# The state-space phase of a hybrid network: one recurrence instruction a step, B rows spread by DMA, products three steps ahead

**Profile.** One profiled execution on the slowest core, in us unless ns is written; L12 is line 12 of the kernel. 1 busy time (PEld: TensorE's weight loads), 2 busy tenths in 40 slices (PEclk: granted clock), 3 DMA queues, 4 the chain that ended last, 5 costly groups with the idle time before them and its releaser, 6 DMA issues. The chain is left out here.

```text
span 12513.5 us, 160298 instructions
## 1 busy us (share of the span) xinstructions
PE 10024.5 (80%) x58762; PEld 5266.2 (42%) x58762; DVE 7778.4 (62%) x8750; ACT 6272.2 (50%) x10676; POOL 5958.8 (48%) x5001
## 2 busy tenths in 40 slices
PE   6787777877787777755547999999999999789997
PEld 2332333333332322344445555555555555433334
DVE  3888888888888888744444555544455554354432
ACT  3655565556655555411114666666666665323333
POOL 3777777777777777655562322322232321001110
PEclk8999999999999999978878999999999999889988
DMA  0000000000000000065540000000000000300003
GB/s 29 7 1 0 3 8 6 1 2 7 7 1 1 7 0 1 5 168 153 153 139 36 1 4 1 4 4 1 4 4 1 4 1 9 117 2 1 1 1 124
DMA packets 148704, 319.86 MB, mean 26 GB/s; under 512 B 15239, under 2 KB 69615, under 8 KB 145624
## 3 DMA queue, kind: packets, MB, share of 16 engines
q0 software_dynamic: 51840, 169.91, 4.6%
q1 hardware_dynamic: 93592, 135.19, 3.3%
q10 hardware_dynamic: 2496, 4.49, 0.1%
HBM read 270.73 MB, written 38.54 MB: 25 GB/s over the span
## 5 line engine op out<-in xcount | busy, mean ns | idle before, releaser
L813 POOL TENSOR_TENSOR a_dBu<-a_du,a_Bs 128x960 f32<-128x960 f32 (+1 forms) x1280 | 2737.8, 2139 | 153.7 <-ACT a_Bs L748 147.3
L618 DVE TENSOR_TENSOR_SCAN a_H<-a_pA,a_carry,a_dBu 128x480 f32<-128x480 f32 (+1 forms) x2048 | 2325.1, 1177 | 261.3 <-POOL a_dBu L813 238.8
L403 PE MATMUL a_pY<-a_hC,cst 128*128 128x480 f32 (+1 forms) x5120 | 2348.4, 583 | 11.2 <-ACT a_Y L768 9.6
L758 ACT ACTIVATE a_pA<-a_delta,a_al 128x480 f32<-128x480 f32 (+1 forms) x2560 | 1634.7, 648 | 1157.9 <-DVE a_H L618 1146.0
L629 DVE TENSOR_TENSOR a_hC<-a_H,a_pC 128x960 f32<-128x960 f32 (+1 forms) x1280 | 1426.6, 1115 | 298.0 <-PE a_pC L403 142.6
L403 PEld LDWEIGHTS a_pY<-a_hC,cst 128*128 128x128 f32 x5120 | 1025.4, 202 | 626.8 <-issue 493.4
L403 PE MATMUL a_pC<-a_stk,a_sel 96*128 96x480 bf16 (+1 forms) x1280 | 486.1, 380 | 997.4 <-DVE a_hC L629 995.6
L748 ACT ACTIVATE a_Bs<-a_pB 128x480 f32<-128x480 f32 (+1 forms) x1280 | 698.1, 545 | 666.6 <-POOL a_dBu L813 415.1
L922 POOL DMA_INDIRECT b_gath<-b_tab,b_idx x648 | 729.5, 1126 | 498.8 <-PE b_pS L973 270.1
L973 PE MATMUL b_pS<-cst,b_gath 128*128 128x128 f32 x2592 | 425.2, 342 | 583.8 <-DVE b_gath L1051 583.8
L2238 POOL TENSOR_TENSOR c_KF<-c_KF,c_dg 128x1056 f32<-128x1056 f32 x192 | 384.5, 2003 | 1050.4 <-DVE c_MX L2007 1049.2
(11 more groups left out here) (420 smaller groups left out, 19100.8 us busy)
## 6 DMA issues: line engine op xcount, KB each, us to landing
d_W<-in_d_w SPq DMA_DIRECT2D x32, 1024.0 KB, 7.3
f_W<-in_f_w SPq DMA_DIRECT2D x32, 1024.0 KB, 7.7
b_tab<-b_TT SPq DMA_DIRECT2D x32, 576.0 KB, 11.9
b_gath<-b_tab,b_idx POOLq DMA_INDIRECT x648, 3.6
a_szi<-a_sz SPq DMA_DIRECT2D x36, 256.0 KB, 3.1
a_sz<-a_zb SPq DMA_DIRECT2D x16, 480.0 KB, 3.0
c_W<-in_c_W SPq DMA_DIRECT2D x8, 947.5 KB, 4.8
X<-in_x SPq DMA_DIRECT2D x4, 1152.0 KB, 9.2
```

The lines of the kernel that those rows point to most:

```text
L403: return pe.matmul(out, lhsT, rhs, start=start, stop=stop, skip_group_check=True)
L618: v.tensor_tensor_scan(H[:, g % 2, h, 0:z][:, way], pA[:, h, 0:z][:, way], dBu[:, g % 3, h, 0:z][:, way], 0.0 if u % 5 == 0 else carry[:, ...
L758: s.activation(pA[:, h, 0:size(g)], delta[:, u % 2, h, 0:size(g)], ACT.Exp, scale=al[:, o + 2 * d, h, n:n + 1]).then_inc(S(kind), 1)
L813: g.tensor_tensor(dBu[:, i % 3, :, 0:z], du[:, u % 2, :, 0:z], Bs[:, i % 2, 0:z].unsqueeze(1).broadcast_to([128, 2, z]), ALU.mult).then_in ...
```

**Timings so far.**

| what | value |
|---|---|
| time, median of 3 runs | 12566.65 us (12557.41 to 12574.52) |
| profiled execution | 12515.33 us, span 12513.5 us |
| first scan begins | 223.25 us after the span's start |
| loop over the 1280 steps ends | about 5263 us |
| phase ends | about 5344 us |
| mean granted TensorE clock | 0.926 of full speed |
| VectorE busy in the span | 7778.4 us (62%) |

**Computes.**

```
x = layernorm(X); xi, z = split(in_proj(x))        # 2 x 256 channels
xc = silu(depthwise_conv3x3(xi))
for each of 4 directions (row-wise, column-wise, and both reversed):
    dt, B, C = split(x_proj(xc))                    # 8 + 16 + 16 rows
    delta = softplus(dt_proj(dt))
    for t:  h = h * exp(delta_t * A) + (delta_t * xc_t) * B_t     # 16 states a channel
            y_t = sum over the 16 states of h * C_t
    out += y + D * xc
X = X + out_proj(layernorm(out) * silu(z))
```

**Modification.** It edits `layer0` alone (the function `experts` is also moved within the file, word for word).

- **Recurrence.** `pA` has three banks. A step's factors for the two halves lie end to end across the border of two adjoining banks (0 and 1 in even steps, 1 and 2 in odd ones), with one column before each half. `H` and `dBu` have the same layout, 2 x 480 + 2 columns. The factor of the extra column is zero, and `dBu` holds the carried state there, so that one scan of 962 columns does both halves. `joined` on GpSimd puts the state there; `carry` is copied on ScalarE.
- **B by DMA.** `b_spread`, `pB` and the copy L748 are gone. `fb` takes the whole projection, `b_store` writes its 16 B rows to DRAM once a unit, and `b_load` reads two rows into all 128 partitions, into one of three buffers, once every two steps.
- **Order.** `dbu` runs three steps ahead (four buffers); `hc`, `c_spread` and `add` of a step come one step later, behind the next step's `scan`. `proj` moves on once a step and is finished at step 11.
- **Softplus.** The two roundings of L787 move to ScalarE as two instructions (`sp_more`, `sp_round`), and `sp` has one buffer.
- **Entry and exit.** The first scan waits for the maps of two chunks; the rest of the first `front` goes into the first units, two background moves a step. Before each unit, background jobs are put until the chunks that the next unit reads are in the order. The last batch's passes are in another order, and its `back` pieces are put as soon as their part of Y is out, from the last five units on.

```diff
--- before.py
+++ after.py
...
-    Bs = ph.sb("Bs", [128, 2, CS])
-    dBu = ph.sb("dBu", [128, 3, 2, CS])
-    H = ph.sb("H", [128, 2, 2, CS])
+    NB, ND, AHEAD = 3, 4, 3
+    Bs = ph.sb("Bs", [128, NB, 2, CS])
+    dBu = ph.sb("dBu", [128, ND, 2 * CS + 2])
+    H = ph.sb("H", [128, 2, 2 * CS + 2])
...
+    pA = ph.ps("pA", [128, 3, 512])
...
+    pAf = pA[:, :, :].rearrange("p k c -> p (k c)")
+
+    def span(t, g):
+
+        t = t[:, 0:2 * size(g) + 2]
+        return t[:, ::-1] if units[g // N][2] else t
+
+    def factors(g):
+        at = 512 * (g % 2 + 1) - size(g) - 1
+        return span(pAf[:, at:at + 2 * size(g) + 2], g)
...
+    banks, freed, bank = [((), k) for k in range(8)], {}, {}
...
             k = 9 * b + c
+            while ("y_out", (y_last(k),)) not in ph.rank:
+                yield
...
         yield from take("px", u)
+        ph.put("b_store", u)
...
-    drain(front(0))
-    drain(proj(0))
-    G = NU * N
+    def first_maps():
+        yield from norm(0, 0)
+        yield from both(norm(0, 1), gate(0, 0))
+        yield from both(convs(0, 0), gate(0, 1))
+        yield from proj(0)
+
+    def rest_of_front():
+        yield from norm(0, 2)
+        yield from convs(0, 1)
+        yield from gate(0, 2)
+        yield from norm(0, 3)
+        yield from convs(0, 2)
+        yield from gate(0, 3)
...
+        yield from convs(0, 4)
+        yield from gate(0, 4)
...
+    def ready_for(u):
+
+        b, o, d, ck = units[u]
+        last = 4 if o or ck == 4 else ck
+        return all(("si_out", ("conv", b, h, last)) in ph.rank for h in range(2))
+
+    drain(first_maps())
...
+    banks[:] = [(signals, k) for signals, k in banks if k < 2]
+    for p in range(NB):
+        ph.put("b_load", p)
...
+    todo = [rest_of_front()]
+    nxt = iter(())
+    for g in range(G):
+        u, n = divmod(g, N)
+        if n == 0:
+            b = u // UB
+            if u % UB == 0:
+                todo += ([back(b - 1)] if b else []) + ([front(b + 1)] if b + 1 < B else [])
+            if u == NU - 5:
+                todo.append(back(B - 1))
+            if u + 1 < NU:
+                while not ready_for(u + 1):
+                    further()
+            nxt = proj(u + 1) if u + 1 < NU else iter(())
+        ph.put("scan", g)
+        put_at("exp", g + 1)
+        ph.put("carry", g)
+        put_at("c_spread", g - 1)
+        put_at("add", g - 2)
+        put_at("hc", g - 1)
+        put_at("dbu", g + AHEAD)
+        if n == 1 and u:
+            ph.put("y_out", u - 1)
+        if n == 9:
+            ph.put("inject", u)
+        if (g + AHEAD) % 2:
+            p = (g + AHEAD) // 2 + NB
+            if p < G // 2:
+                while ("b_store", (2 * p // N,)) not in ph.rank:
+                    next(nxt)
+                    further()
+                ph.put("b_load", p)
+        while n == N - AHEAD - 2 and next(nxt, "end") != "end":
+            further()
+        next(nxt, None)
+        for _ in range(2 if u < 4 else 1):
+            further()
+    ph.put("c_spread", G - 1)
+    ph.put("add", G - 2)
+    ph.put("hc", G - 1)
     ph.put("add", G - 1)
     ph.put("y_out", NU - 1)
-    drain(back(B - 1))
+    while todo:
+        further()
...
+                elif kind == "b_store":
+                    u = key[0]
+                    z = CHUNK[units[u][3]][1]
+                    sy.wait_ge(S("dts"), u + 1)
+                    sy.dma_start(b_rows[u, :, 0:z], fb[0:N, 0:z]).then_inc(S("b_stored"), 16)
...
+                    if p >= NB:
+                        sy.wait_ge(S("dbu"), 2 * (p - NB) + 2)
+                    z = size(2 * p)
+                    sy.dma_start(Bs[:, p % NB, :, 0:z], b_rows[u, n:n + 2, 0:z].unsqueeze(0).broadcast_to([128, 2, z])
+                                 ).then_inc(S(f"b_loaded{p % NB}"), 16)
...
@@ -484,6 +594,7 @@
                     p = taken("px", key)[0:96, 0:z]
                     if kind == "px_mid":
                         pe.wait_ge(S("px_high"), u + 1)
+                        pe.wait_ge(S("dts"), u + 1)
                         mm(p, nsel[0:32, :], stk[0:32, u % 2, 0:z], False, True).then_inc(S("px_less1"), 1)
...
-                elif kind == "b_spread":
+                elif kind == "c_spread":
...
-                        pe.wait_ge(S("b_copy"), g)
-                    mm(pB[:, 0:size(g)], sel[:, n:n + 1].broadcast_to([96, 128]), stk[:, u % 2, 0:size(g)]
-                       ).then_inc(S(kind), 1)
...
                         pe.wait_ge(S("hc"), g)
...
                 elif kind == "scan":
                     g = key[0]
-                    u, n = divmod(g, N)
-                    z, d = size(g), units[u][2]
-                    way = slice(None, None, -1) if d else slice(None)
                     v.wait_ge(S("dbu"), g + 1)
-                    if u % 5:
-                        v.wait_ge(S("carry"), g - N + 1)
+                    v.wait_ge(S("joined"), g + 1)
+                    v.wait_ge(S("exp"), 2 * g + 2)
                     if g >= 2:
                         v.wait_ge(S("carry"), g - 1)
                         v.wait_ge(S("hc"), g - 1)
-                    for h in range(2):
-                        v.wait_ge(S("exp"), 2 * g + h + 1)
-                        v.tensor_tensor_scan(H[:, g % 2, h, 0:z][:, way], pA[:, h, 0:z][:, way],
-                                             dBu[:, g % 3, h, 0:z][:, way],
-                                             0.0 if u % 5 == 0 else carry[:, h, n:n + 1], ALU.mult,
-                                             ALU.add).then_inc(S(kind), 1)
+                    v.tensor_tensor_scan(span(H[:, g % 2, :], g), factors(g), span(dBu[:, g % ND, :], g),
...
+                    v.wait_ge(S("scan"), g + 1)
...
                     if u >= 2:
                         s.wait_ge(S("c_spread"), N * (u - 1))
-                        s.wait_ge(S("b_spread"), N * (u - 1))
                     s.activation(stk[0:32, u % 2, 0:z], p[0:32, 0:z], ACT.Copy).then_inc(S("px_high"), 1)
                     if u:
                         s.wait_ge(S("dt"), 2 * u)
-                    s.activation(fb[96:104, 0:z], p[96:104, 0:z], ACT.Copy).then_inc(S("dts"), 1)
+                        s.wait_ge(S("b_stored"), 16 * u)
+                    s.activation(fb[0:104, 0:z], p[0:104, 0:z], ACT.Copy).then_inc(S("dts"), 1)
...
-                    if u:
-                        s.wait_ge(S("sp_rest"), k - 1)
-                    s.activation(sp[:, h, 0, 0:z], taken(kind, key)[:, 0:z], ACT.Abs).then_inc(S("sp_abs"), 1)
+                    if k:
+                        s.wait_ge(S("sp_rest"), k)
...
-                    s.activation(sp[:, h, 0, 0:z], sp[:, h, 0, 0:z], ACT.Exp, scale=-1.0).then_inc(S(kind), 1)
+                    s.activation(sp[:, 0, 0:z], sp[:, 0, 0:z], ACT.Exp, scale=-1.0).then_inc(S(kind), 1)
+                    s.wait_ge(S("sp_exp"), k + 1)
+                    if k:
+                        s.wait_ge(S("delta"), k)
+                    s.activation(sp[:, 1, 0:z], sp[:, 0, 0:z], ACT.Identity, bias=K["one"]).then_inc(S("sp_more"), 1)
...
-                    s.wait_ge(S("sp_exp"), k + 1)
+                    s.wait_ge(S("sp_more"), k + 1)
+                    s.activation(sp[:, 1, 0:z], sp[:, 1, 0:z], ACT.Identity, bias=less1[:, :]).then_inc(S("sp_round"), 1)
...
-                elif kind == "b_spread":
-                    g = key[0]
-                    s.wait_ge(S("b_spread"), g + 1)
-                    if g >= 2:
-                        s.wait_ge(S("dbu"), g - 1)
-                    s.activation(Bs[:, g % 2, 0:size(g)], pB[:, 0:size(g)], ACT.Copy).then_inc(S("b_copy"), 1)
+                    s.activation(delta[:, u % 2, h, 0:z], sp[:, 0, 0:z], ACT.Ln, bias=K["one"]).then_inc(S(kind), 1)
...
-                    for h in range(2):
-                        if g:
-                            s.wait_ge(S("scan"), 2 * g - 1 + h)
-                        s.activation(pA[:, h, 0:size(g)], delta[:, u % 2, h, 0:size(g)], ACT.Exp,
+                    for h in ((0, 1), (1, 0))[g % 2]:
+                        k = g % 2 + h
+                        if k == 1 and g:
+                            s.wait_ge(S("scan"), g)
+                        elif g >= 2:
+                            s.wait_ge(S("scan"), g - 1)
+                        else:
+                            wait_lent(s, 2 + k)
+                        if g % (5 * N) < 2 and not (d and h):
+                            at = 511 if d else 0 if h else 511 - CS
+                            s.activation(pA[:, k, at:at + 1], K["one"], ACT.Copy, scale=0.0).then_inc(S("parted"), 1)
+                        at = (1 - d if h else 512 - d - z)
+                        s.activation(pA[:, k, at:at + z], delta[:, u % 2, h, 0:z], ACT.Exp,
                                      scale=al[:, o + 2 * d, h, n:n + 1]).then_inc(S(kind), 1)
...
+                        s.wait_ge(S("joined"), g + 1)
```

(108 more changed lines are left out.)

749 lines of the change are left out of this document (379 added, 370 removed).

**Predicted.** VectorE was taken to set the loop's pace, with dependent chains before and after it. Terms -468 - 332 + 230 + 100 - 83 + 45 + 12 - 57 + 8 = -545 us gave 12020 from 12567; range 11800 to 12310.

**Effect.** Faster: a run takes 4.3% less time than it did.

The changed kernel takes 12034.01 us (median of 4 runs, 12019.25 to 12045.72) against 12570.58 (4 runs, 12557.41 to 12584.92): a ratio of 0.9572, 95% interval 0.9556 to 0.9589. The forecast was 12020 in a range of 11800 to 12310. The profiled execution took 12019.25 us, its span 12017.4. By that number the prediction was right; by its own steps it was right only in part, since one saving that was put far too large and one loss that mostly stayed away made up for each other.

What follows compares the result with a forecast made beforehand.

Steps and rivals of the forecast that it cites:

- the step: VectorE's loop: one scan, `hc` a step later, gives 3.13 us; 1024 steps save 0.39 us, 256 save 0.27: -468 us.
- wait for `dBu`: Scans in the loop: products three steps ahead remove their 332 us wait; at the other end half stays, -166.
- ScalarE in order: `px`, `y_out`, `inject`: ScalarE's queue in the loop: late work ahead of the exps delays scans, +230 us; +130 if overlapping other waits.
- `proj` and background: Loop: `proj` at half speed, convs holding `pM` banks, TensorE's load: +100 us, between 0 and +300.
- entry: first scan, stalls of the first units: Before and after loop start: first scan at 140 us, -83; 15 us stall at three unit boundaries, +45 (0 to 100).
- exit: tail: After the loop: seven of nine output pieces move into the last five units, leaving about 24 us: -57.
- VectorE's work moved into the loop: VectorE's own work moved into the loop: 12 us from the entry's other chunks, 8 us from the exit.
- The other end that the prediction kept: VectorE's quiet steps: if the 0.13 us gap stays, a step takes 3.34 us and the saving is 200 us.
- ScalarE's 2.9 us a unit: ScalarE's queue: `px` makes a scan 1.6 us late, `y_out` and a copy cost about 0.5, `inject` 0.8.
- the lumps: Where both `pM` banks are held, `proj` goes in one lump, `sp_max` behind its chain; within the +100 us term.
- the 3 us of the prediction: B's DMA loads: a 480 KB pair lands in 3.0 us, hidden behind about 12 us of steps.
- ScalarE sets the step: Rival, loop: other work ahead of the second exp keeps steps near 3.34 us, 268 us more, about 12290; chance 0.17.

**Why the prediction was right, and which of its steps were not.**

Term by term, forecast and measured, by the differences of VectorE's busy time and waits between the two traces (us):

| term | forecast | measured |
|---|---|---|
| the step | -468 | about -280 |
| wait for `dBu` | -332 | -330 |
| ScalarE in order: `px`, `y_out`, `inject` | +230 | about -5 (scans behind an exp +35, `pC` and the rest -40) |
| `proj` and background | +100 | about +203 |
| entry: first scan, stalls of the first units | -83 +45 | -104 +33 |
| exit: tail | -57 | -58 |
| VectorE's work moved into the loop | +12 +8 | +18 |

*The step that failed* is the one on the order: "VectorE's queue runs scan g, `hc` g-1, scan g+1: neither neighbour needs the other." Of values that is true, of buffers not. `H` has two, so scan g+1 writes where `hc` g-1 reads, and waits for the instruction just ahead of it; the third buffer turned the gap of 0.13 us into an overlap of 0.08, 3.34 to 3.12 us a step. The other end that the prediction kept, -200, is about what the quiet steps alone give, at 0.19 us each (3.53 to 3.34). The measured -280 is worked out: VectorE's busy time in the loop fell by 235 us although 18 us of work moved into it, and its short gaps, which no wait explains, fell from 146 to 121 us. That it is more than 200 fits steps with another VectorE instruction behind `hc`, which did lose the gap: the loop has 316 VectorE instructions beside scans and `hc`, and if each stands in such a place, they are 66 us at 0.21 each, an estimate.

*What came about at a fraction of its price* is ScalarE's 2.9 us a unit. The mechanism is there, as the waits behind an exp show: 58 us in the loop, 0.7 us a unit, where the kernel before had 25 us. A `px` of the new kernel that makes a scan late:

```profile
1219.68 2.16 DVE L723 TENSOR_TENSOR_SCAN a_H<-a_pA,a_dBu 128x962 f32<-128x962 f32 x1
...
1221.43 3.38 PE L515 MATMUL a_pM<-a_XC,a_w_x 128*104 128x480 f32 x4
...
1224.85 0.56 ACT L813 ACTIVATE a_stk<-a_pM 32x480 bf16<-32x480 f32 x1 [2.18 <-PE a_pM L515]
1225.10 1.13 DVE L732 TENSOR_TENSOR a_hC<-a_H,a_pC 128x960 f32<-128x960 f32 x1
...
1225.77 1.23 ACT L873 ACTIVATE a_pA<-a_delta,a_al 128x480 f32<-128x480 f32 x2
...
1227.18 2.16 DVE L723 TENSOR_TENSOR_SCAN a_H<-a_pA,a_dBu 128x962 f32<-128x962 f32 x1 [0.95 <-DVE a_hC L732]
```

The passes end 5.13 us behind a scan's start (5.34 in the earlier trace rows), two copies and both exps follow up to 1227.00, and the scan starts 0.18 us later, although `hc`, which the view names, had ended at 1226.23. Against a step of 3.34 us the scan is 0.82 us late, not 1.6: the step is longer than the 3.13 that the prediction counted with. And it doesn't happen in every unit. One that is on time:

```profile
4564.50 2.16 DVE L723 TENSOR_TENSOR_SCAN a_H<-a_pA,a_dBu 128x962 f32<-128x962 f32 x1
...
4565.89 1.77 PE L515 MATMUL a_pM<-a_XC,a_w_x 128*104 128x480 f32 x4
...
4568.62 0.64 ACT L873 ACTIVATE a_pA<-a_delta,a_al 128x480 f32<-128x480 f32 x1
...
4570.97 2.16 DVE L723 TENSOR_TENSOR_SCAN a_H<-a_pA,a_dBu 128x962 f32<-128x962 f32 x1
```

Here the passes take 1.77 us and end 3.16 behind the scan's start. The two copies fall into time in which ScalarE would wait for the scan, the exp behind them is done at 4569.26, and the scan at 4570.97 is on time, 3.33 us after the one before it (4567.64). Of the loop's 79 `px`, 32 end about 5 us behind a scan's start, the others earlier; 39 waits with 34 us stand behind the copies of a `px`. In the kernel before, the median is 3.6 us: the instance in the earlier trace rows was a late one, and it was taken for every unit's. The passes themselves are no faster than before (the group over the loop: count, busy, mean ns; in the same window of the kernel before, 240 such take 158.8 us, 791 ns each):

```profile
L515 PE MATMUL a_pM<-a_XC,a_w_x 128*104 128x480 f32 x252 | 164.9, 783 | 6.5 <-DVE a_XC L692 6.5
```

The waits for `pC`, which `inject` was to lengthen, fell outside the first units, from 143 to 105 us. The run with `hc` behind its own scan has 49 us more of them than the new kernel, so the later `hc` is what pays here; the prediction had left it out.

*Right mechanism, wrong size*: the lumps. The prediction named them (both `pM` banks held, `proj` in one lump, `sp_max` behind its whole chain) and put +100 with 300 as the upper end. The new `XC`, `delta`, `rs` and `zt` waits are 254 us against 35; without the 16 of them that lie in the three long steps of the first units, +203. The run with one bank for convs and gates confirms the place: 165 us come back.

*As forecast*: the waits for `dBu` (the run with one step ahead gives 177 of the 332 to the distance); the loads, for which GpSimd waits nowhere in the loop though the DMA share went from 0.01 to 0.21 (the trace gives no landing time for them, so the 3 us of the prediction stay open); the tail, of which the loop gives back more than the 8 us forecast; the first scan at 119 us, earlier than 140. Three quarters of the early start are paid back in the first units.

So the sum came out, -545 against -537 in the medians, by luck: the step saved some 190 us less than forecast and the lumps cost 100 more, and against that ScalarE's order cost 235 less and the entry came out some 35 better. The rival "ScalarE sets the step" gave the true step of 3.34, for a wrong reason.

**What to carry to other kernels.**

When an instruction is moved behind its successor to free it from a dependence, check the buffers as well as the values: with two buffers in turn the next writer waits for the reader that now stands directly ahead of it, and the gap only changes sides. A background that runs two chains side by side can hold every bank that a deadline needs; here, letting its convs and gates hold one gave 165 us. Before a stall of an in-order engine is costed from one instance, count in how many units it stands like that. And where a view names an engine that had long been done, look for the end that always stands the same short time ahead of the start.

**What the runs showed of the hardware that was not expected.**

- Between two VectorE instructions, a wait for the one just ahead costs 0.13 us of gap against 0.08 us of overlap without it, 0.21 us in all, and as much for a buffer that is to be written again as for a value (3.34 us a step in the new kernel, 3.36 with `hc` behind its own scan, 3.12 with neither).
- A scan that waits for an exp of ScalarE starts 0.18 us after the exp's end (100 of the loop's 116 waits of a scan: 0.13 to 0.19).
- One scan over 962 columns across the border of two banks takes 2.159 us on average, 0.05 less than two of 481 on the same columns; from scans within one bank 2.14 was worked out, so the border costs 0.02 us at most. An initial value from SBUF costs a scan 0.06 us (1.202 and 1.140).
- A load that spreads two rows over 128 partitions, 480 KB every two steps beside everything else, never made GpSimd wait. The stores of `z` on the same queue, 480 KB, take 4.9 us to land instead of 3.0.
